# The rotation's partition exchange by two transfers inside SBUF in place of four ScalarE pieces

## The edit

ScalarE writes only `qk_raw` (slots 4 and 8). A new SyncE job, `swaps`, stands between `rows` and `reciprocals`; it waits for `qk_raw` of this step and for the `rope` of the step before, then copies each half of `qk_raw` to the other half of `qk_swap` by two transfers of 64 partitions by 512 floats (128 KB each). GpSimd multiplies by cosines after `k_ok`, and waits for both transfers before it multiplies `qk_swap` by the sines.

```diff
-QK_OUT_AT = [{(0, 0): 4, (0, 1): 6, (0, 2): 7, (1, 0): 8, (1, 1): 9, (1, 2): 10},
-             {(0, 0): 4, (0, 1): 6, (1, 0): 8, (1, 1): 10}]
+QK_OUT_AT = [{(0, 0): 4, (1, 0): 8}, {(0, 0): 4, (0, 1): 6, (1, 0): 8, (1, 1): 10}]
-SP_ORDER = ["stacks", "sums", "parts", "rows", "reciprocals"]
+SP_ORDER = ["stacks", "sums", "parts", "rows", "swaps", "reciprocals"]
@@ SyncE, step(n, job)
+                if job == "swaps" and n.has(5) and not n.second(5):
+
+                    reach_all(sp, n, (k_ok, 1, 6, 0), (rope_ok, 1, 5, 0))
+                    for to, of in ((slice(0, 64), slice(64, 128)), (slice(64, 128), slice(0, 64))):
+                        sp.dma_start(qk_swap[to], qk_raw[of]).then_inc(swap_in, 16)
@@ GpSimd, job "rope"
                     reach(pool, k_ok, n, 1, 6)
                     nc.gpsimd.tensor_tensor(qk_cos[:, :, :], qk_raw[:, :, :], cos_t, ALU.mult)
+                    reach(pool, swap_in, n, 32, 6)
                     nc.gpsimd.tensor_tensor(qk_swap[:, :, :], qk_swap[:, :, :], sin_t, ALU.mult).then_inc(rope_a, 1)
@@ ScalarE, qk_out
-                if lot == 0:
-                    return nc.scalar.activation(qk_raw[:, w], src, ACT.Identity, bias=cols[0][:, w:w + 1])
-                to, of = (slice(0, 64), slice(64, 128)) if lot == 1 else (slice(64, 128), slice(0, 64))
-                return nc.scalar.activation(qk_swap[to, w], src[of], ACT.Identity, bias=cols[0][of, w:w + 1])
+                return nc.scalar.activation(qk_raw[:, w], src, ACT.Identity, bias=cols[0][:, w:w + 1])
```

More of the change, by code:

```diff
@@ L222, in build @@
         q_ps, k_ps, q_ok, k_ok = sem("q_ps"), sem("k_ps"), sem("q_ok"), sem("k_ok")
-        rope_a, rope_ok = sem("rope_a"), sem("rope_ok")
+        rope_a, rope_ok, swap_in = sem("rope_a"), sem("rope_ok"), sem("swap_in")
         rest_ok, parts_ok = sem("rest_ok"), sem("parts_ok")
```

## The program it belongs to

```python
x = x + attn_a(layernorm(x))   # 16 heads of 8, rotary positions on q and k
x = x + ffn(layernorm(x))      # one 128x128 matrix (W plus a low-rank product) and a bias
x = x + attn_b(layernorm(x))   # 16 heads of 8, scaled weights, no rotation
x = x + ffn(layernorm(x))

def _rope(x):                  # attention a only, per head
    x1, x2 = (x[..., :D // 2], x[..., D // 2:])
    return jnp.concatenate([x1 * cos - x2 * sin, x2 * cos + x1 * sin], axis=-1)
```

## Baseline

| | |
|---|---|
| time, median of 3 runs | 1053.47 us (1053.29 to 1058.21) |
| profiled execution | 1057.52 us, span 1055.7 us |
| PE busy | 1000.6 us (95%) |
| DVE busy | 815.8 us (77%) |
| ACT busy | 846.9 us (80%) |
| POOL busy | 684.0 us (65%) |
| 16 DMA engines, queue q1 | 52.6% busy, 152.64 MB |
| ACT `qk_swap` pieces | 128 of 469 ns, 60.1 us |
| load of `xa`, 256 KB, from issue to landing | 3.0 us (median of 16) |
| load of `xr`, 256 KB, from issue to landing | 3.8 us (median of 16) |
| PE busy in 300 to 400 us and in 800 to 900 us | 99.71 and 99.90 us |
| matmuls in the same two stretches | 998 and 1027 |

### Its profile

One profiled execution on the slowest core, in us unless ns is written; L12 is line 12 of the kernel. 1 busy time (PEld: TensorE's weight loads), 2 busy tenths in 40 slices (PEclk: granted clock), 3 DMA queues, 4 the chain that ended last, 5 costly groups with the idle time before them and its releaser, 6 DMA issues.

```text
span 1055.7 us, 31063 instructions
## 1 busy us (share of the span) xinstructions
PE 1000.6 (95%) x9868; PEld 667.1 (63%) x9868; DVE 815.8 (77%) x1801; ACT 846.9 (80%) x1858; POOL 684.0 (65%) x924
## 2 busy tenths in 40 slices
PE   3499999999999999999999999999999999999994
PEld 2155666666666666666666666666666666666653
DVE  1387788888888888888888888888888888887842
ACT  4259898888888888888888888888888888887682
POOL 6677888888988888886565455545554555455233
PEclk9999999999999999999999999999999999999997
DMA  8554465556455545555654565555555655654411
GB/s 226 158 142 120 131 160 140 148 150 166 143 137 165 143 135 155 153 152 141 169 151 136 155 172 147 143 159 158 148 140 157 170 146 139 158 162 139 108 47 54
DMA packets 153498, 153.70 MB, mean 146 GB/s; under 512 B 34526, under 2 KB 135006, under 8 KB 143838
## 3 DMA queue, kind: packets, MB, share of 16 engines
q1 hardware_dynamic: 153414, 152.64, 52.6%
HBM read 114.85 MB, written 35.65 MB: 143 GB/s over the span
## 4 chain that ended last, share of the span: by engine, by line
PE 86%; DVE 6%; DMA 3%; issue 2%; POOL 1%; ACT 1%; SPq 1%; DVEq 0%; POOLq 0%; ACTq 0%
PE ps_pv L714 24%; PE ps_mx L701 22%; PE ps_st L688 21%; PE ps_small L760 6%; DVE mx L609 5%; PE ps_small L774 3%; PE ps_small L766 3%; PE ps_small L745 3%; PE ps_small L742 2%; PE ps_small L731 2%; PE ps_small L752 1%; DMA pack_rows<-in_pack_rows 1%; DMA k_dram<-part 1%; DMA ks<-k_dram 1%; DVE stat L575 0%
## 5 line engine op out<-in xcount | busy, mean ns | idle before, releaser
L609 DVE TENSOR_REDUCE mx<-ps_mx 128x2 f32<-128x512 f32 x1024 | 687.4, 688 | 187.2 <-PE ps_mx L701 176.3
L493 ACT ACTIVATE pt<-ps_st 128x512 f32<-128x512 f32 x1024 | 593.3, 598 | 142.2 <-PE ps_st L688 136.1
L701 PE MATMUL ps_mx<-ks,qs 100*128 100x256 bf16 x2048 | 400.9, 278 | 23.7 <-DMA ks<-k_dram 14.2
L688 PE MATMUL ps_st<-qs,ks 102*128 102x256 bf16 x2048 | 393.1, 274 | 0.8 <-ACT pt L493 0.7
L714 PE MATMUL ps_pv<-pt,vpad 128*32 128x256 f32 x4096 | 274.1, 385 | 0.8 <-ACT pt L493 0.5
L688 PEld LDWEIGHTS ps_st<-qs,ks 102*128 102x128 bf16 x2048 | 177.5, 97 | 128.3 <-issue 74.9
L701 PEld LDWEIGHTS ps_mx<-ks,qs 100*128 100x128 bf16 x2048 | 186.6, 99 | 100.9 <-DVE mx L609 50.9
L441 POOL TENSOR_TENSOR x1b<-x,pack_rows 128x256 f32<-128x256 f32 x64 | 46.7, 730 | 211.6 <-DVE x L634 174.6
L714 PEld LDWEIGHTS ps_pv<-pt,vpad 128*32 128x32 f32 x4096 | 107.0, 109 | 98.8 <-issue 44.3
L418 POOL TENSOR_TENSOR ctxn<-o_sb,rb 128x512 f32<-128x512 f32 x64 | 81.5, 1274 | 14.5 <-DMA rb<-rsum_dram 14.5
L760 PE MATMUL ps_small<-pack_second,ctxn 128*128 128x128 f32 x512 | 81.2, 282 | 7.4 <-POOL ctxn L418 7.2
(11 more groups left out here) (70 smaller groups left out, 977.7 us busy)
## 6 DMA issues: line engine op xcount, KB each, us to landing
qs<-q_dram SPq DMA_DIRECT2D x64, 576.0 KB
ks<-k_dram SPq DMA_DIRECT2D x192, 192.0 KB
rb<-rsum_dram SPq DMA_DIRECT2D x128, 128.0 KB
q_dram<-part SPq DMA_DIRECT2D x64, 192.0 KB
k_dram<-part SPq DMA_DIRECT2D x192, 64.0 KB
xa<-in_x SPq DMA_DIRECT2D x16, 256.0 KB, 3.0
xr<-in_x SPq DMA_DIRECT2D x16, 256.0 KB, 3.8
mid<-x SPq DMA_DIRECT2D x16, 256.0 KB, 5.7
```

The costliest lines, as they stand in the source:

```text
L493: nc.scalar.activation(pt[:, u, h % 4], ps_st[:, ST_BANK[h]], ACT.Exp, scale=float(D) ** -0.5).then_inc(exp_ok, 1)
L609: nc.vector.tensor_reduce(mx[:, n.ring(2, 2), :, h], ps_mx[:, h % 2], AX, ALU.max, negate=True).then_inc(mx_ok, 1)
L688: last = mm(ps_st[:, ST_BANK[h], s], ks[0:KALL, r, h, s * 128:s * 128 + 128], qs[0:KALL, r, h, :], start=True, stop=True)
L701: last = mm(ps_mx[:, h % 2, i], qs[0:KMAX, r, h, i * 128:i * 128 + 128], ks[0:KMAX, r, h, :], start=True, stop=True)
```

## Expected

The prediction took a loop through GpSimd's and SyncE's in-order queues to bound the first half: 5.4 + 5.1 + 0.5 + 3.3 + 3.9 = 18.2 us a step, 98 us more over 31 intervals, less perhaps 12: about 1138 us, 8 in 10 between 1090 and 1172.

## Timing with the edit

The kernel now needs 4.7% more time.

The changed kernel takes 1104.45 us (median of 4 runs, 1103.33 to 1106.74), the kernel before 1054.24 us beside it: a ratio of 1.0472, with a 95% interval of 1.0439 to 1.0504. It is slower by 50 us. The profiled execution took 1103.81 us, its span is 1102.0 us. In the rows, SPq is SyncE issuing transfers. Part stores are the transfers of the three bf16 parts to `q_dram` and `k_dram`; mrow, `mid` and the loads `xa` and `xr` are further transfers in SyncE's order, and mxp, x1b and xb are jobs in GpSimd's.

The account below looks back on a forecast made before the run.

Parts of the forecast that it names:

- the loop: First half: rotation, splits, part stores, mrow, x load, swaps, landing, next rotation, closed through two in-order queues; 18.2 us a step.
- end of rotation to end of splits: On GpSimd, from the rotation's end to the end of its splits in the next step, x1b, xb, mxp between: 5.4 us.
- part stores and mrow issued: On SyncE, from the end of the splits to the end of the mrow issue: 5.1 us, three k_dram issues taking 3.4.
- x load and gap ahead of the swaps: On SyncE, the xa load that comes next in every other step: 0.5 us on average.
- swaps issued and landed: Two swap issues on SyncE and their landing: 3.3 us, estimated from the 3.0 us of the xa load.
- rest of the rotation: On GpSimd, the multiplication by the sines and two additions until the rotation ends again: 3.9 us.
- the second term: On SyncE, end of the splits to end of the mrow issue: 5.1 us, from 304.85 to 309.95.
- The lead: Stores and stacks run ahead of the scores; this was to take up perhaps 12 us of the loss, once.
- ScalarE's relief: Four 0.47 us pieces fewer in each of 32 steps could bring first-half steps to 15.0 us, saving about 13 us.
- The landing: Swap transfers' arrival, within the 3.3 us for issues and landing, estimated from the 3.0 us of the xa load.

## Afterwards

### Why the prediction was right about the loop and too high in its size

**The direction and the mechanism held.** The prediction was that the transfers, issued by SyncE behind the part stores, tie the rotation of one step to that of the step before, and that this loop is longer than a step. The main cause of the 50 us is this: GpSimd's wait for transfers that SyncE issues only after the part stores, which wait for GpSimd's own splits of the last rotation. With the four ScalarE pieces kept and the same transfers going to a tile that nobody reads, the kernel took 1060.7 us; with GpSimd's wait for them added, and nothing else, 1103.8 us, as the changed kernel's 1104.5 us. With the swaps of the changed kernel issued one place earlier in SyncE's order it took 1071.6 us. Neither the traffic by itself nor the missing pieces explain the outcome.

**The terms of the loop.** The prediction added up five terms to 18.2 us a step. In the timeline of the changed kernel GpSimd ends a rotation at 313.16 us, the splits at 318.52, SyncE ends the mrow issue at 321.86 and issues the swaps at 322.68, GpSimd starts on `qk_swap` at 326.22 and ends the rotation at 330.07:

| term | predicted us | measured us |
|---|---|---|
| end of rotation to end of splits | 5.4 | 5.4 |
| part stores and mrow issued | 5.1 | 3.3 |
| x load and gap ahead of the swaps | 0.5 | 0.8 |
| swaps issued and landed | 3.3 | 3.5 |
| rest of the rotation | 3.9 | 3.9 |
| sum | 18.2 | 16.9 |

**The step that was mis-sized** is the second term. It is the time from the end of the splits to the end of the mrow issue, and it was read from one step of the kernel before, in which the three k_dram issues within it took 3.36 us. The timeline of that kernel up to 480 us shows them at about 1.9 us in nearly every step without a store of `mid`, and at 3.1 to 4.5 us in 10 of the 11 steps with one, where it had been issued about 1 us before the k_dram stores. Here are two neighbouring steps of it:

```profile
304.58 0.43 SPq L338 DMA_DIRECT2D mid<-x  x1
305.63 3.36 SPq L300 DMA_DIRECT2D k_dram<-part  x3
320.83 1.88 SPq L300 DMA_DIRECT2D k_dram<-part  x3
```

In the changed kernel SyncE waits for the splits after the `mid` store, some 4 us pass between the store and the k_dram stores, and the issues take 1.9 us in nearly all steps. That the nearness of the `mid` store makes them long is read from these steps; no run changed it alone. The x load was also counted in every other step only; `xa` and `xr` take turns, so one of them stands there in each step.

With 16.64 us between rotations over the whole first half, against 15.05 before, 31 intervals give 49 us and not the 98 that were predicted. Of the 49 us too many, 40 are the length of the loop, 1.3 us in each interval. The rest comes from putting the loop into all 31 intervals: at the start of the run, the second to the seventh of the changed kernel took only 12.8 to 15.7 us.

**The lead that was to take up 12 us did not.** The prediction took 12 us off, as a lead of stores and stacks over the scores, with no row for the figure. From the last rotation's sine product to the end of the span the kernel before takes 1055.7 - 481.4 = 574.3 us and the changed one 1102.0 - 529.6 = 572.4 us: 2 us were taken up. So the two errors have opposite signs, and that 10 us of the 49 were offset was luck. The remaining 39 us are 34 us in the predicted 1138 us, because its sum was rounded down by 1.5 us and started from the median of the kernel before, 1053.5 us, while the profiled execution compared here took 1057.5 us.

**ScalarE's relief** was put at about 13 us. With the exchange left out altogether, neither pieces nor transfers, the kernel took 1047.5 us beside 1055.5 us of the kernel before: 8 us, real, but below the estimate. The rotations themselves followed each other at (468.4 - 14.6) / 31 = 14.64 us in place of 15.05, 12.6 us less in the 31 intervals, about the estimate; but the profiled execution of the kernel before lay 2 us above the median beside it and that of the other 1.3 us below its own, so the size is left at the 8 us of the medians. In the changed kernel it is not to be seen, because TensorE waits for GpSimd and no longer for ScalarE.

**The landing** of the swaps was taken from the `xa` load, 3.0 us for 256 KB. The 128 KB swaps landed in 2.3 us at best and 2.9 us in the median. The Trainium skill, page "DMA: Bandwidth & Descriptors", section "Anatomy of one DMA — SWDGE (gpsimd) path", gives a fixed cost of about 2.0 us and bytes at 436 GB/s for transfers issued from GpSimd. That makes an estimate of 2.3 us for 128 KB. These were issued from SyncE; the best of them agrees with the estimate, and the median is 0.6 us above it.

**The place in the order** changes the landing too. With the swaps issued ahead of the part stores, so that the part stores follow right behind them, the DMA engines' busy share in 300 to 400 us went from 0.53 to 0.66 and the swaps' median landing from 2.9 to 4.7 us; that kernel took 1074.4 us although the loop through the part stores was cut. With the swaps right behind the part stores the share was 0.61, and the median landing 2.7 us. That the part stores behind the swaps delay them is argued from this and not tested by itself. The Trainium skill, page "DMA: Bandwidth & Descriptors", section "Issuing engines are not separate DMA queues", says that transfers of all engines run on the same 16 DMA engines and interleave. In every run here SyncE issued all transfers, so no run shows what a second issuing engine would change.

### What to carry to other kernels

Before a copy on a compute engine is replaced by a transfer, follow the issuing queue: list what stands ahead of the new transfer in its order, what each of those waits for, and see whether one of the waits leads back to the consumer of the transfer. Where it does, and the sum around that loop is longer than what the engines need for a step, the sum is the step time. Idle time on the engines doesn't help then: here VectorE, ScalarE and GpSimd each stood idle 24 to 31% of the time in 200 to 400 us. Read each term over several steps, as issue times can alternate between steps, and try the position of the new transfer in the queue's order before judging the transfer itself.

### What the runs showed that was not expected

Issuing the same three k_dram transfers (64 KB each) cost SyncE 1.9 us in most steps of the kernel before, and 3.1 to 4.5 us in 10 of the 11 steps in which a 256 KB store had been issued about 1 us ahead of them; with some 4 us between them, in the changed kernel, they took 1.9 us. With the swaps ahead of the part stores and mxp first on GpSimd, the issues of the two swaps, otherwise mostly 1.2 us, took 1.7 to 3.7 us in every step that had an x load and a `mid` store ahead of it.

Two extra transfers of 128 KB a step for which GpSimd does not wait cost 5 us in all. SyncE and its transfers then had 23% of the chain that ended last; which of the two costs the time is not separated.

And with mxp moved ahead of x1b and xb on GpSimd, TensorE's wait for it fell by 7.6 us in 200 us, about 0.6 us a step, and the time did not move (1074.2 us against 1074.4 us). Other waits grew: the swaps' median landing went from 4.7 to 5.5 us, and VectorE's wait for GpSimd's rstd from 2.6 to 20.8 us in those 200 us.
